# An attention and mixture-of-experts kernel: group loop unrolled, one pair of stacks per group parity, maxima inside the feed-forward steps

**Profile.** The page is one execution under the profiler, slowest core; times in us unless marked ns, Lnnn a source line. Parts: engine busy times, 40 slices in busy tenths (PEclk is TensorE's granted clock), DMA queues, the critical chain, the costliest instruction groups (busy, mean ns, idle before and its releaser), DMA issues.

```text
span 694.0 us, 13282 instructions
## 1 busy us (share of the span) xinstructions
PE 619.3 (89%) x3859; PEld 281.4 (41%) x3860; DVE 484.6 (70%) x1194; ACT 366.5 (53%) x505; POOL 140.8 (20%) x204
## 2 busy tenths in 40 slices
PE   4849969999996997899979999978999999999996
PEld 2612127888884332232323333223333324333343
DVE  7599955444442786479738888854888887885684
ACT  2500234555553565366636666653665666677673
POOL 5347792000000177100000000000000003430110
PEclk9855559999997899699969999996999999999898
DMA  7469501111113244111021111020111102202011
GB/s 224 155 214 293 168 26 48 48 46 49 46 43 99 87 120 116 33 34 54 19 71 52 65 55 56 31 59 31 57 60 55 62 25 74 64 1 54 1 32 30
DMA packets 41089, 49.61 MB, mean 71 GB/s; under 512 B 4587, under 2 KB 31355, under 8 KB 40835
## 3 DMA queue, kind: packets, MB, share of 16 engines
q1 hardware_dynamic: 32243, 38.05, 17.6%
q10 hardware_dynamic: 6736, 6.56, 3.1%
q0 software_dynamic: 2048, 4.20, 2.5%
HBM read 33.90 MB, written 14.84 MB: 70 GB/s over the span
## 4 chain that ended last, share of the span: by engine, by line
PE 75%; POOL 7%; issue 6%; DVE 6%; ACT 4%; DMA 2%; SPq 0%; DVEq 0%; ACTq 0%; POOLq 0%
PE psO L791 19%; PE psS L767 17%; PE psM L752 17%; PE psO L1212 5%; POOL slot_x L1028 4%; ACT probs L579 3%; PE psS L1174 3%; PE psS L1175 3%; PE psS L1176 3%; PE psS L772 2%; PE psM L1203 2%; POOL W L1092 2%; DVE junk L664 2%; DMA QA<-mparts 1%; PE psM L706 1%
## 5 line engine op out<-in xcount | busy, mean ns | idle before, releaser
L579 ACT ACTIVATE probs<-psS 128x1024 f32<-128x1024 f32 (+3 forms) x320 | 270.4, 895 | 180.4 <-PE psS L767 95.4
L661 DVE TENSOR_REDUCE mpart<-psM 128x1 f32<-128x512 f32 x384 | 242.3, 684 | 57.8 <-PE psM L752 57.6
L752 PE MATMUL psM<-KB,QB 72*128 72x512 bf16 (+3 forms) x640 | 219.8, 390 | 17.5 <-DVE mpart L664 8.3
L767 PE MATMUL psS<-QA,KA 75*128 75x512 bf16 (+3 forms) x640 | 181.5, 361 | 26.0 <-issue 14.1
L791 PE MATMUL psO<-probs,VA 128*16 128x512 f32 (+3 forms) x1280 | 147.1, 532 | 0.0
L752 PEld LDWEIGHTS psM<-KB,QB 72*128 72x128 bf16 x640 | 55.8, 100 | 197.1 <-DVE mpart L661 87.4
L664 DVE CUSTOM_DVE_ANT_0 junk<-psM,causal 128x128 bf16<-128x128 f32 (+3 forms) x256 | 114.6, 488 | 28.1 <-PE psM L752 26.0
L767 PEld LDWEIGHTS psS<-QA,KA 75*128 75x128 bf16 x640 | 61.0, 101 | 78.6 <-ACT probs L579 21.3
L1318 POOL DMA_INDIRECT W<-slot_y,rt_si x32 | 30.7, 958 | 139.4 <-DMA slot_y<-ff_y 129.9
L1236 DVE TENSOR_TENSOR probs<-probs,psS 128x512 f32<-128x512 f32 x39 | 26.8, 687 | 37.4 <-PE psS L1176 33.2
L772 PE MATMUL psS<-behind,identb 128*128 128x128 bf16 x256 | 51.6, 230 | 0.0
(11 more groups left out here) (165 smaller groups left out, 502.7 us busy)
## 6 DMA issues: line engine op xcount, KB each, us to landing
QB<-qparts SPq DMA_DIRECT2D x19, 288.0 KB
KB<-kparts SPq DMA_DIRECT2D x16, 288.0 KB
KA<-kparts SPq DMA_DIRECT2D x16, 288.0 KB
QA<-qparts SPq DMA_DIRECT2D x16, 288.0 KB
attn_raw<-xnT SPq DMA_DIRECT2D x12, 256.0 KB, 2.4
slot_x<-zeros SPq DMA_DIRECT2D x1, 2496.0 KB, 11.7
ff_xg<-slot_x SPq DMA_DIRECT2D x39, 64.0 KB, 1.8
slot_y<-ff_y SPq DMA_DIRECT2D x39, 64.0 KB, 1.5
```

Of the source, the lines that this page charges most:

```text
L579: nc.scalar.activation(probs[:, q % 2, 2 * p:2 * p + 2, 0:w], psS[:, 2 * p:2 * p + 2, 0:w], ACT.Exp, scale=SCALE).then_inc(s_exp, 1)
L661: nc.vector.tensor_reduce(out=mpart[:, h, i, c:c + 1], in_=psM[:, n % 3, :], axis=AX.X, op=ALU.max).then_inc(m_red, 1)
L752: nc.tensor.matmul(psM[:, n % 3, 0:w], QB[0:SK, i // TC, h, i % TC * P:(i % TC + 1) * P], KB[0:SK, c, h, 0:w], start=True, stop=True).then ...
L767: last = nc.tensor.matmul(psS[:, h, 0:w], KA[0:SKM, j // TC, h, j % TC * P:(j % TC + 1) * P], QA[0:SKM, c, h, first:CW], start=True, stop= ...
```

**Timings so far.**

| What | Before |
|---|---|
| median of 3 runs | 698.93 us (697.76 to 701.75) |
| span of the profiled execution | 694.0 us |
| TensorE busy | 619.3 us (89%), 3859 matmuls |
| VectorE busy | 484.6 us (70%) |
| ScalarE busy | 366.5 us (53%) |
| GpSimd busy | 140.8 us (20%) |
| DMA | 49.61 MB, mean 71 GB/s |
| chain that ended last | TensorE 75%, GpSimd 7%, issue 6%, VectorE 6%, ScalarE 4%, DMA 2% |
| a full-width maximum on VectorE (128x512) | 684 ns, 384 of them |
| a feed-forward step's VectorE operations | 687 ns (product), 290 ns (subtraction), 292 ns (copy) |
| a step's ScalarE operations | 598, 597 and 277 ns |

**Task.**

```python
xn = _layernorm(x, axis=-1)                       # x: 1 x 2048 x 128

# attention: 16 heads, d_k = 8
qkv = jnp.einsum('bsm,qhkm->qbhsk', xn, w_qkv)
Q, K, V = (qkv[0], qkv[1], qkv[2])
scores = jnp.einsum('bhsk,bhtk->bhst', Q, K) / jnp.sqrt(d_k)
scores = jnp.where(causal, scores, -jnp.inf)
attn = jnp.einsum('bhst,bhtk->bhsk', jax.nn.softmax(scores, axis=-1), V)
s = jnp.einsum('bsd,md->bsm', attn_cat, w_o)      # attn_cat: the heads side by side

# feed-forward: 8 experts of 512, two for each token
logits = xn @ gate_w.T
routing_weights, selected = phi_routing(logits)   # top 2, with a jitter mask and softmax weights
for e in range(8):
    h = _silu(xn @ w1[e].T) * (xn @ w3[e].T)
    out = out + wte[:, e:e + 1] * (h @ w2[e].T)

return x + s * _silu(out)
```

**Modification.** The loops over groups and over feed-forward steps become straight code, and the waits on computed values become waits on constants. There is one pair of stacks for each parity of the group, `Q[g % 2]` and `K[g % 2]`, which both passes read. Group 0's stacks are loaded once, ahead of the feed-forward layer; the weights' high halves lie in the pair of group 1, which is loaded after the layer (`second_stacks`). The 64 blocks of group 0's last chunk, and one turn, become items of the feed-forward steps, two a step (`step_items`). For them two of the three banks of `psM` are kept; the turned hidden tile has one bank in place of two, and the turned tokens go to `psO`, beside the step's output. The other items, those of groups 1 to 3, are spread by cost from the sixth unit of group 0 to 85% of the units' cost. GpSimd's 32 gathers, which stood ahead of all its attention work, are issued one for each unit, and the sum of the gathered rows follows at the last group's first unit.

```diff
-AHEAD_ITEMS = blocks(1, 0) + after(TURN_LAG, blocks(1, 1), ("turn", 1, 0)) + after(TURN_LAG, blocks(1, 2), ("turn", 1, 1))
-REST_ITEMS = after(TURN_LAG, blocks(0, 3), ("turn", 0, 2))
-FIRST_ITEMS = [(it[0], 0, *it[2:]) for it in AHEAD_ITEMS]
-LOOP_ITEMS = REST_ITEMS + after(TURN_LAG, AHEAD_ITEMS, ("turn", 0, 3))
-LAST_ITEMS = REST_ITEMS + [("turn", 0, 3)]
+def maxima_items():
+
+    items, before = [], None
+    for g in range(NG):
+        for s in range(NC):
+            new = blocks(g, s)
+            items += new if before is None else new[:TURN_LAG] + [("turn", *before)] + new[TURN_LAG:]
+            before = (g, s)
+    return items + [("turn", *before)]
...
+EARLY_ITEMS = last_block(0, NC - 2) + 1
+FFN_ITEMS = last_block(0, NC - 1) + 1
+PER_STEP = 2
+def step_items(step):
+
+    n = EARLY_ITEMS + PER_STEP * (step - 2)
+    return min(n, FFN_ITEMS), min(n + PER_STEP, FFN_ITEMS)
+def item_bank(n):
+
+    if n < EARLY_ITEMS:
+        return n % 3
+    if n < FFN_ITEMS:
+        return 1 + n % 2
+    return (0, 1 + (FFN_ITEMS - 2) % 2, 1 + (FFN_ITEMS - 1) % 2)[(n - FFN_ITEMS) % 3]
+MAX_END = 0.85
+FIRST_UNIT = 5
+def unit_shares():
+
+    cost = [unit_columns(*u)[1] + 60 for u in UNITS] * NG
+    total_u, total_i = sum(cost), sum(item_cost(it) for it in ITEMS[FFN_ITEMS:])
+    begin = sum(cost[:FIRST_UNIT])
+    share, n, done_u, done_i = [], FFN_ITEMS, 0, 0
+    for u in cost:
+        done_u += u
         n0 = n
+        while n < NITEM and done_i < total_i * (done_u - begin) / (total_u * MAX_END - begin):
+            done_i += item_cost(ITEMS[n])
             n += 1
+        share.append((n0, n))
     return share
...
-        QA = sb("QA", [P, NC, HG, CW], BF16)
-        KA = sb("KA", [P, NC, HG, CW], BF16)
-        QB = sb("QB", [P, NC, HG, CW], BF16)
-        KB = sb("KB", [P, NC, HG, CW], BF16)
+        Q = [sb(f"Q{b}", [P, NC, HG, CW], BF16) for b in range(2)]
+        K = [sb(f"K{b}", [P, NC, HG, CW], BF16) for b in range(2)]
...
-        halves = [a[:, :, :, :].rearrange("p c h n -> p (c h n)").bitcast(F32) for a in (QA, KA)]
+        halves = [a[:, :, :, :].rearrange("p c h n -> p (c h n)").bitcast(F32) for a in (Q[1], K[1])]
...
+            def second_stacks():
+
                 for p in range(NC):
-                    load_k(KA, 0, p, ka_in[p])
-                    load_q(QA, 0, p, qa_in[p])
-                    if p < NC - 2:
-                        load_m(0, p, qa_in[p])
+                    load_k(1, p)
+                    load_q(1, p)
+                set_rows(1)
...
-            for n in range(2 * NT):
-                fin.gather(pool, route, slot_y, n)
-
-            with pool.Fori(0, NG - 1) as g:
...
+            cut_maxima(0, NC - 1)
             ffn.pool(pool)
+            for n, (g, c, j) in enumerate(ALL_UNITS):
+                if n < 2 * NT:
+                    fin.gather(pool, route, slot_y, n)
+                for k in range(*SHARE[n]):
+                    it = ITEMS[k]
+                    if it[0] == "block" and k == last_block(it[1], it[2] // TC):
+                        cut_maxima(it[1], it[2] // TC)
+                if c == NC - 1 and j % TC == TC - 1 and g < NG - 1:
+                    pool.wait_ge(o_mm, n + 1)
+                    place_v(g + 1, j // TC)
+                if g == NG - 1 and (c, j) == (0, 0):
+                    fin.pool_mix(pool, route)
+                    fin.pool_gate_den(pool)
...
-            with pe.Fori(0, NG - 1) as g:
-                attention(g, LOOP_ITEMS, LOOP_SHARE)
-            attention(NG - 1, LAST_ITEMS, LAST_SHARE, last=True)
+            for t in range(ffn.EARLY, ffn.STEPS):
+                ffn.pe(pe, t, ident, psS, psM, psO, max_item)
+            ffn.pe_end(pe)
+            for g in range(NG):
+                attention(g, last=g == NG - 1)
...
+    def turned(psO):
+
+        return psO[:, P:2 * P]
...
+    def pe(self, pe, s, ident, psS, psM, psO, max_item):
         nc = self.nc
+        if self.live(s, 1):
+            b = (s - 1) % 2
...
+            for w, done in ((0, self.u1_mm), (1, self.u3_mm)):
+                self.three_passes(psS[:, 2 * b + w, :], self.xT_high[:, b, :], self.xT_low[:, b, :], w, first
+                                  ).then_inc(done, 1)
+        if self.live(s, 0):
+            pe.wait_ge(self.x_in[s % 3], s // 3 * 16 + 16)
+            self.wait(pe, self.t_ok, s)
+            self.wait(pe, self.y_ok, s - 3)
+            nc.tensor.transpose(self.turned(psO), self.xg[:, s % 3, :], ident[:, :]).then_inc(self.t_mm, 1)
+        if self.live(s, 2):
+            pe.wait_ge(self.h_ok, s - 1)
+            self.wait(pe, self.ht_ok, s - 2)
+            if s == self.EARLY:
+                pe.wait_ge(self.m_red, EARLY_ITEMS)
+            for c in range(FC):
+                last = nc.tensor.transpose(psM[:, 0, c * P:(c + 1) * P], self.hh[:, s % 2, c * P:(c + 1) * P],
+                                           ident[:, :])
+            last.then_inc(self.ht_mm, 1)
+        if s >= self.EARLY:
+            for n in range(*step_items(s)):
+                max_item(n)
+        if self.live(s, 3):
+            b = (s - 3) % 2
+            first = self.columns.pop(s - 3)
+            pe.wait_ge(self.ht_ok, s - 2)
+            self.wait(pe, self.t_ok, min(s + 1, MT))
+            self.wait(pe, self.y_ok, s - 3)
+            for c in range(FC):
+                last = nc.tensor.matmul(psO[:, 0:D], self.hT[:, b, c * P:(c + 1) * P],
+                                        self.W2[:, c * D:][:, bass.ds(first, D)], start=(c == 0), stop=(c == FC - 1))
+            last.then_inc(self.y_mm, 1)
...
+        if s >= self.EARLY:
+            for n in range(*step_items(s)):
+                max_item(n)
+        if self.live(s, 3):
+            dve.wait_ge(self.y_mm, s - 2)
+            self.wait(dve, self.y_out[s % 3], 16 * (s // 3 - 1))
+            nc.vector.tensor_copy(self.y[:, s % 3, :], psO[:, 0:D]).then_inc(self.y_ok, 1)
```

More of the change, by code:

```diff
@@ L57 @@
 UNIT_AT = {u: q for q, u in enumerate(UNITS)}
-MOUT0 = 16 * NC
+ALL_UNITS = [(g, c, j) for g in range(NG) for c, j in UNITS]
+MTURNS = 2
+MOUT0 = 16 * MTURNS
 NU = len(UNITS)
+PARTS_IN = 16 * (NPART + 1)
 NPAIR = 2 * NU
@@ L66, in unit_columns, with blocks, turn_at, last_block @@
     return first, CW - first
[L69 to L76, removed]
+def blocks(g, s):
+    return [("block", g, i, c, h) for c in range(s + 1) for i in range(s * TC, (s + 1) * TC) for h in range(HG)]
 TURN_LAG = 7
-AHEAD_ITEMS = blocks(1, 0) + after(TURN_LAG, blocks(1, 1), ("turn", 1, 0)) + after(TURN_LAG, blocks(1, 2), ("turn", 1, 1))
-REST_ITEMS = after(TURN_LAG, blocks(0, 3), ("turn", 0, 2))
-FIRST_ITEMS = [(it[0], 0, *it[2:]) for it in AHEAD_ITEMS]
-LOOP_ITEMS = REST_ITEMS + after(TURN_LAG, AHEAD_ITEMS, ("turn", 0, 3))
-LAST_ITEMS = REST_ITEMS + [("turn", 0, 3)]
[L88 to L98, removed]
+def maxima_items():
[6 more added lines that the diff above has]
+    return items + [("turn", *before)]
+ITEMS = maxima_items()
+NITEM = len(ITEMS)
+def turn_at(g, s):
+    return ITEMS.index(("turn", g, s))
+def last_block(g, s):
+    return max(n for n, it in enumerate(ITEMS) if it[0] == "block" and it[1] == g and it[2] // TC == s)
 def block_width(i, c):
@@ L106, in item_cost, with bank_before @@
     return block_width(it[2], it[3]) + 200 if it[0] == "block" else 60
[L109 to L115, removed]
+FFN_BEFORE = 12
+EARLY_ITEMS = last_block(0, NC - 2) + 1
[10 more added lines that the diff above has]
+    return (0, 1 + (FFN_ITEMS - 2) % 2, 1 + (FFN_ITEMS - 1) % 2)[(n - FFN_ITEMS) % 3]
+BANK = [item_bank(n) for n in range(NITEM)]
+def bank_before(n):
+    return max((k for k in range(n) if BANK[k] == BANK[n]), default=-1)
+BEFORE_IN_BANK = [bank_before(n) for n in range(NITEM)]
+MAX_END = 0.85
[7 more added lines that the diff above has]
+        done_u += u
         n0 = n
-        while n < len(items) and done_i < total_i * (done_u / total_u - begin) / (end - begin):
-            done_i += item_cost(items[n])
+        while n < NITEM and done_i < total_i * (done_u - begin) / (total_u * MAX_END - begin):
+            done_i += item_cost(ITEMS[n])
             n += 1
-        share.append(n - n0)
+        share.append((n0, n))
     return share
[L124 to L135, removed]
+SHARE = unit_shares()
 PIECES = [(c, 0, CW) for c in range(NC - 1)] + [(NC - 1, 0, CW // 2), (NC - 1, CW // 2, CW)]
@@ L235, in build @@
         kset = sem("kset")
-        kone_in = sem("kone_in")
+        rows_set = [sem(f"rows_set{b}") for b in range(2)]
         v_set = sem("v_set")
@@ L239, in build @@
         o_zero = sem("o_zero")
[L240 to L243, removed]
+        k_in = [[sem(f"k_in{b}{p}") for p in range(NC)] for b in range(2)]
+        q_in = [[sem(f"q_in{b}{p}") for p in range(NC)] for b in range(2)]
+        m_in = [[sem(f"m_in{b}{p}") for p in range(NC)] for b in range(2)]
         va_in = sem("va_in")
@@ L282, in load_q @@
+            def load_q(g, p):
```

(236 more changed lines are left out.)

290 lines of the change are left out of this document (55 added, 235 removed).

**Outcome.** Faster: a run takes 3.7% less time than it did.

| What | Before | After |
|---|---|---|
| median of 4 runs | 698.35 us (696.94 to 701.75) | 672.19 us (667.93 to 676.96) |
| ratio of times | | 0.9626, 95% interval 0.9559 to 0.9694 |
| span of the profiled execution | 694.0 us | 674.4 us (the execution's own time: 676.16 us) |
| TensorE busy | 619.3 us | 615.6 us |

What follows compares the result with a forecast made beforehand. Where the change acts, TensorE's stream was taken to set the time, with holes in it. The terms -30 - 4 + 18 - 9 = -25 us gave 674 us, with 660 to 688 us in 8 cases of 10.

Steps and rivals of the forecast that it cites:

- 30 us of removed holes: TensorE's waits for stacks, for the maxima's split and at the group loop's two back edges all vanish, saving 30 us.
- 4 us of clock: Work after each TensorE hole runs at a lower granted clock; removing the holes was estimated to save 4 us.
- 18 us of longer feed-forward steps: Feed-forward layer: some 33 steps at +0.55 us each, 0.43 us from two items and the rest from the shared bank.
- 9 us given back by attention: Attention: 64 items fewer, at 0.15 us an item, save 9 us.
- The back edges: Group loop's two back edges: TensorE waits 14.1 us in "issue", which straight code should remove.
- The stacks loaded behind the feed-forward layer: Behind the feed-forward stage: scores wait 5.6 us for stacks, inside a stretch of about 8 us; resident stacks should remove it.
- The split of the maxima: First group: TensorE waits 7.8 us for the split, queued on GpSimd behind 32 gathers; spreading the gathers should remove it.
- The mechanism that was named: Feed-forward step: output matmuls wait for turn, copy and subtraction in the bank shared with turned tokens, 0.1 to 0.2 us.
- The slope of 0.15 us: Attention: cost of an item, from a group with 164 items at 112 us and the last with 65 at 97 us.

**Why the sum came out and its terms did not.**

The prediction was 674 us, and 672.19 us were measured. It summed four terms: 30 us of removed holes, 4 us of clock, 18 us of longer feed-forward steps, and 9 us given back by attention. The sign of the net is right. All four terms were off, the clock most of all, and their errors cancelled.

**The main cause of the gain is the group loop, written out.** With that alone, and stacks, items and gathers as before, the kernel took 669.00 us against 697.12 us, a ratio of 0.9605 (0.9541 to 0.9669); the whole change has 0.9626 (0.9559 to 0.9694). All the rest of the change nets to nothing that these runs can tell from zero: it costs some 27 us in the feed-forward steps and gives about as much back.

- *The back edges, forecast at 14.1 us of idle TensorE and a part of 4 us for the clock.* The place was right and the clock was mis-sized. Groups 1 and 2 fell from 117.6 and 119.8 us to 106.0 us each with the loop alone written out, 25.4 us in all, of which 14.1 us were the idle stretches. The other 11.3 us, by subtraction, go with the clock: TensorE's busy time in the two groups fell by 11.6 us for the same matmuls. The window behind the first back edge, in the kernel before, shows it:

```profile
351.00:360.00 9.00, 8.51 (x31) 2.97 (x30) 4.55 (x7) 3.67 (x4) 0.00 (x0) 0.50 0.18 63
```

  TensorE was busy for 8.51 of these 9 us, at half its clock (0.50, the 1.2 GHz level), where the written-out loop has 1.00 in the group's first 15 us. The Trainium skill, "TensorE: Matmul & The Clock Gate", section "HAM oscillation — how this bites in real kernels", describes the same pattern: a kernel that waits at each tile starts each next tile at half the clock. The traces agree, with 0.50 behind each of these holes.
- *The stacks loaded behind the feed-forward layer, forecast at 8 us.* The place was right, the hole too large: scores waited 5.6 us for them, and now start 0.5 us behind the last output matmuls, so 5 us went; the rest of the 8 us is the drain of the feed-forward pipeline, which stays. The clock behind this hole came on top. In the kernel before, the first scores ran at half the clock:

```profile
222.30:232.00 9.70, 9.68 (x34) 3.42 (x35) 4.77 (x8) 3.67 (x4) 0.00 (x0) 0.50 0.38 113
```

  In the changed kernel the first 6.6 us of scores have 1.00. Half of 9.7 us is an estimate of that gain, some 5 us.
- *The split of the maxima, forecast at 7.8 us removed.* Wrong. The wait moved from group 0's last split to group 1's first and grew to 8.8 us, with 19.6 us at a clock of 0.50 behind it, where it had been 9 us. One gather for each unit, in program order, is no spreading in time: GpSimd has nothing to wait for between those units, so it issued eight gathers in a row. They began late, at 265.3 us, when the last feed-forward output had landed (264.5 us); its store was issued behind eight stack loads in the same queue, and that this made it late is argued, not tested. With the gathers alone moved behind the 20th unit, the kernel took 659.42 us, and group 0 took 101.0 instead of 118.4 us.
- *The feed-forward steps, forecast at 33 times 0.55 us, 18 us.* The mechanism that was named, the bank that turned tokens and output share, is right; its size and the part of the items are not. The forecast added 0.43 us of items and 0.1 to 0.2 us of waiting. Measured, a step grew by 0.71 us or a little more, from 2.84 to 3.55 us for most, with or without items, also in the last steps, which hold none. From the first tile's turn to the last one's it makes 27 us (116.9 before, 144.0 after). Without items the chain has 0.39 us of waiting ahead of the output's matmuls, these take 1.13 instead of 0.89 us in the chain, and the first matmul behind them some 0.32 instead of 0.24 us. The items fit in that hole and cost nothing. With a bank of their own for the turned tokens, and no items, a step took 2.83 us and the kernel 648.83 us, 26.3 us less than without items on the shared bank. The Trainium skill, "PSUM — Partial Sum Buffer", section "PSUM bank collisions raise a hardware error", says why the wait can't simply be dropped: two engines on one bank and the same partitions collide even at different columns. No run here shows such a collision.
- *The items taken out of attention, forecast at 9 us.* Too small. Of two kernels without the hole at the split, the changed kernel with its 64 items back in attention took 15.7 us longer than the changed kernel with its gathers later (675.15 against 659.42 us), 0.25 us an item, about the 0.22 us that TensorE spends on one. The slope of 0.15 us came from setting a loop group beside the last group, which has fewer items but also the final products and a split sum; that this diluted the difference is argued, not measured.

By these measurements, with the loop taken from the spans of the profiled executions, the sum is -27 (loop, with its clock), -5 (stacks), -5 (their clock), +1 (split), +5 (its clock, half of the 10.6 us that it lasted longer), +27 (steps) and -16 (items), which makes -20 us. The two spans differ by 19.6 us; that they agree so closely is luck, as the terms come from different pairs of kernels. The medians differ by 26 us, as the profiled execution of the changed kernel lay 4 us above its median, and that of the kernel before some 2.6 us below (its time estimated as its span and the 1.8 us by which other runs exceed theirs). That the forecast came within 2 us is luck too: the clock and the items were put too low, the steps too low as well, the stacks too high, and a hole was counted as gone that stayed.

**What to carry to other kernels.**

Look for holes of the busiest engine before anything else, and price each hole with the slow clock behind it, which cost 11.3 us here beside 14.1 us of idle time at the loop's back edges. Where a step's buffer moves into a bank that another stage writes, the price is the whole chain of copies between two writers, and work put into that step may be free; time a step without the work before pricing it. An in-order engine spreads nothing by program order alone: a blocking wait on a late transfer, ahead of a short urgent operation, hands that transfer's delay to everyone who needs the operation.

**What the hardware showed that was not expected.**

The half clock outlasts the hole. Behind idle stretches of 5.7, 7.8 and 8.4 us in the kernel before, the granted clock stayed at 0.50 for some 9 to 10 us, and behind one of 8.8 us in the changed kernel for 19.6 us, although TensorE's records leave almost no gap there (8.51 of 9 us, whose first 0.5 us still belong to the hole, and 19.60 of 19.60 us). Why the last one lasted twice as long no run shows. The loop over groups left TensorE idle for 5.7 and 8.4 us at its two back edges, with nothing in the profile that it waited for; six and five transfers of instructions fall into these stretches, against one in 6 us within a group, and whether TensorE waited for them isn't shown. The written-out loop has no such stretch: the chain of waits runs from one group into the next without a hole.
